# First FFN of a two-layer kernel in fp32r high and low parts, with work moved between the engines

## The chip, the cores and the metric

The kernel runs on the eight cores of one Trainium2 chip. Each core computes two of the sixteen samples on its own, with no exchange between the cores. The metric is the device time of the slowest core, in microseconds (us).

## What is computed

```python
x = x + tanh(g_xattn[0]) * L0_xattn(layernorm(x), ctx)
x = x + tanh(g_ffn[0])   * L0_ffn(layernorm(x))
x = x + tanh(g_xattn[1]) * L1_xattn(layernorm(x), ctx, ctx)
x = x + tanh(g_ffn[1])   * L1_ffn(layernorm(x))
# x: 16 x 64 x 512, layernorm over the 512
# L0_ffn: x @ kernel + bias + LoRA terms, kernel 512 x 512 in fp32
# L1_ffn: x @ w.T + bias, w = int8 weights times a scale per block of 64
```

L0_xattn is one softmax attention over the 512 positions of a sample (64 channels), L1_xattn has eight heads.

## The kernel before

A core holds its two samples as 128 rows (2 x 64) of 512 numbers. The four stages run once, one behind the other, without loops over tiles; almost every operand is one SBUF tile of 128 x 512, or `[128, 4, 128]` when it is transposed in four column blocks k. The order of work is written out by hand: one instruction list for each engine, and one semaphore for each step. SyncE (SP) issues nearly all loads at the start, in the order `pack_a`, `x_in`, `pack_b`, `bv0_row`, four `lora_ab`, `xt_in`, `kern`, ..., `pack_c`, `q_scale`.

- TensorE starts with dummy matmuls (`keep_warm`, L402), then `m = Wq'Wk` from `pack_a` (64 rows, L409 and L410), the folded query (L418), the scores in natural order (L426, contraction over the 97 rows of `qa` and `ca`), from which VectorE takes row maxima (L686). `max_row` (L433) transposes them, and ScalarE writes them into row 96 of `qa`. Then come the transposed scores (L440, L441), exponentials on ScalarE (L321), and weighted values (L456) that end at `num_ready`.
- VectorE scales the result by a reciprocal (`rec`, L707) and adds it to the input: `x1t` (L711), four blocks for each sample. LoRA matrices are mixed on TensorE (L502), copied (`a_rows`, `b_stack`, `a_t`), and VectorE sums the FFN kernel over its rows (`kern_half` L727, `kern_sum` L729), from which the share of the mean in layernorm is taken off (`u0`, L521, L543, copied into row 64 of `b_stack` by ScalarE, L351).
- The first FFN multiplies `x1t` with `kern` as fp32 (L524, 4 blocks x 2 halves of 256 columns) and adds the LoRA part (L527). TensorE also transposes `x1t` back into bank 4 (L534). VectorE takes its statistics (L747), adds eps, GpSimd (POOL) takes the inverse root (L857), VectorE forms `y0` (L751) and then `x2` in two halves (L761) with statistics (L764). The inverse root number 2 on POOL gives `wq1_s` (L770), which TensorE needs for the second attention (L575).
- The int8 weights of the second FFN become `w1`: blocks 1 and 2 on POOL (L902), 0 and 3 on VectorE (`dequantise`, L737). ScalarE rounds each to `w1_hi` in fp32r (`weight_high`, L356), POOL forms the rest `w1_lo` (`weight_low`, L896). `x3t_hi` and `x3t_lo` are the parts of the moving data there, and three products of parts (L640) stand for one fp32 product.
- `tg` holds the tanh of the four gates. `wo1_g`, `bo_g`, `bq1_s` are scaled small weights (L742 to L744), `tg_rstd` (L691) scales the value projection.
- At the end VectorE forms `y3c` (L843) and `x4` (L848) in two halves, and each half is stored.

Of the kernel before, what the change touches and what calls it, by code (L numbers as in the profile page):

```python
# [10 lines left out]
F32 = mybir.dt.float32  # L11
F32R = mybir.dt.float32r
# [21 lines left out]
QROWS = MAX_ROW + 1  # L34
# [29 lines left out]
def flamingo_pair(nc, a, out):  # L64
    with ExitStack() as ctx:
# [21 lines left out]
        pack_a = sb("pack_a", [C, A_COLS])  # L87
# [62 lines left out]
        x1t = sb("x1t", [P, KC, P])  # L150

# [68 lines left out]
        x1_ready, y0_done = sem("x1_ready"), sem("y0_done")  # L220
        f0_ready, x2_done, x2b_done = sem("f0_ready"), sem("x2_done"), sem("x2b_done")
# [57 lines left out]
        def _(act):  # L279
# [27 lines left out]
            A(tg[:], gates, ACT.Tanh).then_inc(tg_done, 1)  # L307
            act.wait_ge(tr_done, 1)
# [24 lines left out]

            act.wait_ge(q_in, 16)
# [18 lines left out]
            def weight_high(k):  # L353

                act.wait_ge(*w1_made[k])
                A(w1_hi[:, k, :], w1[:, k, :], ACT.Copy).then_inc(w1_hi_done, 1)  # L356

            for k in W_ORDER:
                weight_high(k)
# [32 lines left out]
        def _(pe):  # L392
# [13 lines left out]

            pe.wait_ge(pack_a_in, 16)
# [66 lines left out]
            keep_warm(3, 1)  # L474
# [48 lines left out]
            def under_kernel(h, k):  # L523
                return mm(f0_part[h], x1t[:, k, :], kern[:, k, FFN_PART[h]], start=(k == 0), stop=False)  # L524
# [5 lines left out]
            pe.wait_ge(x1t_done, KC + 1)  # L530
            under_kernel(0, 0)
# [19 lines left out]
            for k in range(1, KC):  # L551
                under_kernel(1, k)
# [49 lines left out]
            keep_warm(2, 2)  # L602
# [56 lines left out]
        def _(dve):  # L659
# [53 lines left out]

# [272 lines left out]
```

## Time and profile before

| | us |
|---|---|
| median of three runs | 54.58 (54.4 to 54.72) |
| the profiled execution, its time | 54.63 |
| its span, slowest core (7) | 52.8 |
| spans of the eight cores | 50.4 to 52.8 |
| TensorE busy | 47.9 (91% of the span) |
| VectorE, ScalarE, GpSimd busy | 31.1, 24.1, 20.0 |

The span of a core runs from its first to its last instruction; the profiled execution has 1.83 us around it. The page gives shares of the span by engine, a chain of the work that ended last, groups of instructions by line, and transfers. In the chain TensorE has 66%, VectorE 7%, the load of `pack_a` 7%, POOL 6%. Busy shares are averages over stages; which wait ends last in a stage is read from the chain and from the timeline.

### The profile page before, as it was taken

How to read it: one execution, taken by the hardware profiler on the slowest of the kernel's cores; microseconds unless marked ns; L12 is line 12 of the kernel's file. 1: busy time of each engine (PE TensorE's matmuls, PEld its weight loads, DVE VectorE, ACT ScalarE, POOL GpSimd, SP SyncE). 2: the span in 40 equal slices, each digit the busy share in tenths (PEclk: the TensorE clock that was granted, in tenths of full speed). 3: DMA queues.
4: the chain of work that ended last, by engine and by line, in shares of the span. 5: the costliest groups of instructions: out<-in, count | busy, mean ns of one | idle time of the engine just before them, and what ended most of it. 6: DMA issues, size and time to landing. Idle time of an engine off the chain costs nothing.

```text
span 52.8 us, 1003 instructions; the slowest of 8 cores (50.4 to 52.8 us)
## 1 busy us (share of the span) xinstructions
PE 47.9 (91%) x382; PEld 34.9 (66%) x382; DVE 31.1 (59%) x73; ACT 24.1 (46%) x53; POOL 20.0 (38%) x27
## 2 busy tenths in 40 slices
PE   4998999999999999999994999999889999999900
PEld 2335437639779898669982968893277759769700
DVE  2403972999802000754999896499457591599830
ACT  1907249754797076900009059704635953250000
POOL 5601703799206300000399230990489000284000
PEclk9999999999999999999999999999999999999999
DMA  0497898999989999993000000000000000000022
GB/s 0 79 366 56 325 341 164 313 369 202 264 329 267 243 315 369 383 378 161 6 0 0 0 0 0 12 6 0 0 0 0 0 6 0 12 0 0 0 101 98
DMA packets 2965, 6.82 MB, mean 129 GB/s; under 512 B 816, under 2 KB 1392, under 8 KB 2704
## 3 DMA queue, kind: packets, MB, share of 16 engines
q1 hardware_dynamic: 2672, 6.36, 40.8%
q10 hardware_dynamic: 288, 0.39, 2.5%
q8 instruction: 3, 0.05, 0.4%
q14 instruction: 2, 0.02, 0.1%
HBM read 6.49 MB, written 0.26 MB: 128 GB/s over the span
## 4 chain that ended last, share of the span: by engine, by line
PE 66%; DVE 7%; DMA 7%; POOL 6%; issue 5%; ACT 3%; DVEq 0%; POOLq 0%
PE banks L456 10%; DMA pack_a<-in_pack_a 7%; PE banks L640 6%; PE banks L426 5%; PE banks L402 5%; POOL w_lo L896 5%; PE banks L440 4%; PE banks L418 4%; PE banks L441 4%; PE banks L502 4%; PE banks L608 3%; DVE kern_sum L729 3%; PE banks L575 2%; PE banks L616 2%; DVE kern_half L727 2%
## 5 line engine op out<-in xcount | busy, mean ns | idle before, releaser
L402 PE MATMUL banks<-const-bfloat16-1.0 128*128 128x512 bf16 (+1 forms) x20 | 7.6, 484 | 0.8 <-PEq L982 0.8
L456 PEld LDWEIGHTS banks<-v,prob 128*128 128x128 f32 x64 | 7.7, 192 | 0.7 <-issue 0.4
L456 PE MATMUL banks<-v,prob 128*128 128x65 f32 x64 | 7.9, 274 | 0.0
L902 POOL TENSOR_TENSOR w<-q_f,q_scale 128x512 f32<-128x512 f32 x2 | 3.4, 1736 | 8.4 <-DMA q_scale<-in_q_scale 8.4
L896 POOL TENSOR_TENSOR w_lo<-w,w_hi 128x512 fp32r<-128x512 f32 x4 | 5.0, 1270 | 1.8 <-ACT w_hi L356 1.4
L321 ACT ACTIVATE prob<-banks 128x512 f32<-128x512 f32 (+1 forms) x6 | 4.2, 739 | 2.8 <-PE banks L441 2.7
L686 DVE TENSOR_REDUCE neg_max<-banks 128x2 f32<-128x1024 f32 x4 | 4.7, 1215 | 1.2 <-PE banks L426 1.2
L402 PEld LDWEIGHTS banks<-const-bfloat16-1.0 128*128 128x128 bf16 x20 | 2.1, 117 | 4.5 <-issue 4.3
L857 POOL TENSOR_TENSOR rstd<-var_eps,neg_half 128x1 f32<-128x1 f32 x4 | 2.2, 555 | 5.4 <-DVE var_eps L669 5.4
L524 PE MATMUL banks<-kern,x1t 128*128 128x256 f32 x16 | 4.1, 390 | 0.1
L524 PEld LDWEIGHTS banks<-kern,x1t 128*128 128x128 f32 x16 | 2.9, 189 | 0.9 <-issue 0.6
L440 PE MATMUL banks<-qa,ca 97*128 97x512 f32 x8 | 3.4, 429 | 0.0
L916 POOL TENSOR_TENSOR y<-x,bias_g 128x256 f32<-128x256 f32 x2 | 1.4, 731 | 4.9 <-DVE x L815 4.9
L356 ACT ACTIVATE w_hi<-w 128x512 fp32r<-128x512 f32 x4 | 2.3, 621 | 2.1 <-DVE w L737 2.1
L707 DVE RECIPROCAL rec<-banks 128x4 f32<-128x4 f32 x2 | 0.4, 176 | 5.0 <-PE banks L456 5.0
L426 PE MATMUL banks<-ca,qa 97*128 97x512 f32 x8 | 3.2, 567 | 0.0
L441 PE MATMUL banks<-qb,cb 128*128 128x512 f32 x8 | 3.2, 396 | 0.0
L876 POOL TENSOR_TENSOR qb<-q_full,qa 64x512 fp32r<-64x512 f32 x2 | 2.6, 1276 | 1.2 <-ACT q_full L298 1.1
L426 PEld LDWEIGHTS banks<-ca,qa 97*128 97x128 f32 x8 | 2.1, 289 | 0.8 <-issue 0.4
L339 ACT ACTIVATE a_sum<-banks 64x1 f32<-64x1 f32 x1 | 0.2, 164 | 5.3 <-PE banks L517 5.3
L891 POOL TENSOR_TENSOR xbt<-xt_in,bv_g 128x512 f32<-128x512 f32 x1 | 1.3, 1272 | 2.9 <-DVE bv_g L702 2.9
L871 POOL TENSOR_TENSOR cb<-ctx,ca 64x512 fp32r<-64x512 f32 x1 | 1.3, 1257 | 2.9 <-ACT ca L287 2.9
(134 smaller groups left out, 99.8 us busy)
## 6 DMA issues: line engine op xcount, KB each, us to landing
lora_ab<-in_lora_ab SPq DMA_DIRECT2D x4, 512.0 KB, 8.0
kern<-in_kern SPq DMA_DIRECT2D x1, 1024.0 KB, 13.6
q_scale<-in_q_scale SPq DMA_DIRECT2D x1, 1024.0 KB, 15.1
bias_rows<-in_bias_rows SPq DMA_DIRECT2D x1, 512.0 KB, 13.6
pack_c<-in_pack_c SPq DMA_DIRECT2D x1, 321.0 KB, 14.3
ctx<-in_ctx ACTq DMA_DIRECT2D x1, 256.0 KB, 3.5
x_in<-in_x SPq DMA_DIRECT2D x1, 256.0 KB, 3.7
xt_in<-in_xt SPq DMA_DIRECT2D x1, 256.0 KB, 10.5
```

The lines of the kernel that those rows point to most:

```text
L321: A(prob[:, b, 2 * g + j.start:2 * g + j.stop, :], pair(b, g)[:, j, :], ACT.Exp).then_inc(exp_done, 1)
L402: mm(bank[b][:, 0:width], idle_stationary, idle_moving[:, 0:width], start=True, stop=True)
L426: last = mm(pair(b, g)[:, j, :], qa[:, b, cols(2 * g + j)], ca[:, b, :], start=True, stop=True)
L440: mm(pair(b, g)[:, j, :], ca[:, b, cols(c)], qa[:, b, :], start=True, stop=False)
L441: last = mm(pair(b, g)[:, j, :], cb[:, b, cols(c)], qb[:, b, :], start=False, stop=True)
L456: last = mm(bank[b][:, k * V1C:k * V1C + V1C], prob[:, b, c, cols(k)], v0[:, c, b, :], start=(c == 0 and k == 0), stop=(c == KC - 1 and k ...
L524: return mm(f0_part[h], x1t[:, k, :], kern[:, k, FFN_PART[h]], start=(k == 0), stop=False)
L640: done = mm(f1_part[h], moved[:, k, :], part[:, k, FFN_PART[h]], start=(first and k == 0), stop=(last and k == KC - 1))
L686: v.tensor_reduce(neg_max[:, b, 2 * g:2 * g + 2], pair(b, g)[:], AX.X, ALU.max, negate=True).then_inc(max_done, 1)
L876: g.tensor_tensor(qb[C:P, b, :], q_full[:, b, :], qa[0:C, b, :].bitcast(F32), ALU.subtract).then_inc(qb_lo_done, 1)
L896: g.tensor_tensor(w1_lo[:, k, :], w1[:, k, :], w1_hi[:, k, :].bitcast(F32), ALU.subtract).then_inc(w1_lo_done, 1)
L902: g.tensor_tensor(w1[:, k, :], q_f32[:, k - 1, :], q_scale[:, k, :], ALU.mult).then_inc(w1_pool_done, 1)
```

## The change

- `pack_a`, `qa` and `ca` get 128 rows in place of 64, 97 and 97; what is new is zero in `pack_a` and `qa` (a memset on POOL that comes first there, and TensorE waits for it) and one in `ca`.
- `tg_rstd` moves from VectorE, between two row maxima, to ScalarE.
- `kern_half` and `kern_sum` move on VectorE from behind `a_t` to ahead of the first reciprocal. `wo1_g`, `bo_g`, `bq1_s` move ahead of the second reciprocal. `dequantise(3)` moves from between the halves of `x2` to ahead of both.
- The first FFN is computed from `x1t_hi`, `x1t_lo`, `kern_hi`, `kern_lo`: four ScalarE roundings of `kern`, one of `x1t`, four POOL subtractions, one VectorE subtraction, and 24 fp32r matmuls of 256 columns in place of 8 fp32 ones. ScalarE rounds the first `w1` block ahead of `x1t_hi`, and the others behind `b_stack`.
- On POOL the inverse root 1 comes behind the first `w1_lo`, and the inverse root 2 behind all four.
- One dummy less of three ahead of `max_row`, two less ahead of `mix_heads`, and one of 512 columns becomes 256.
- `y3c` and `x4` alternate by halves.

```diff
-QROWS = MAX_ROW + 1
+QROWS = P
-        pack_a = sb("pack_a", [C, A_COLS])
+        pack_a = sb("pack_a", [P, A_COLS])
@@ scalar
+            A(tg_rstd[:], tg[:, GX0:GX0 + 1], ACT.Copy, scale=rstd[0][:]).then_inc(tr_done, 1)
...
+            act.wait_ge(kern_in, 16)
+            for k in range(KC):
+                A(kern_hi[:, k, :], kern[:, k, :], ACT.Copy).then_inc(kern_hi_done, 1)
...
+            weight_high(W_ORDER[0])
+            act.wait_ge(x1t_done, 2 * KC)
+            A(x1t_hi[:], x1t[:], ACT.Copy).then_inc(x1t_hi_done, 1)
@@ tensor
+            pe.wait_ge(pack_a_zero, 1)
...
-            keep_warm(3, 1)
+            keep_warm(2, 1)
...
-            def under_kernel(h, k):
-                return mm(f0_part[h], x1t[:, k, :], kern[:, k, FFN_PART[h]], start=(k == 0), stop=False)
+            def under_kernel(h, moved, part, first=False):
+                for k in range(KC):
+                    mm(f0_part[h], moved[:, k, :], part[:, k, FFN_PART[h]], start=(first and k == 0), stop=False)
...
+            pe.wait_ge(x1t_hi_done, 1)
+            pe.wait_ge(kern_hi_done, KC)
+            under_kernel(0, x1t_hi, kern_hi, first=True)
+            pe.wait_ge(kern_lo_done, KC)
+            under_kernel(0, x1t_hi, kern_lo)
+            pe.wait_ge(x1t_lo_done, 1)
+            under_kernel(0, x1t_lo, kern_hi)
...
-            keep_warm(2, 2)
...
-            keep_warm(1, 2)
+            keep_warm(1, 2, T // 2)
@@ vector
+            dve.wait_ge(x1t_hi_done, 1)
+            v.tensor_tensor(x1t_lo[:], x1t[:], x1t_hi[:].bitcast(F32), ALU.subtract).then_inc(x1t_lo_done, 1)
             dve.wait_ge(x1_ready, 1)
             v.bn_stats(stats[1][:, 0, :], bank[4]).then_inc(bn_done[1], 1)
...
             dequantise(0)
+            dequantise(3)
@@ gpsimd
+            g.memset(pack_a[C:P, :], 0.0).then_inc(pack_a_zero, 1)
...
+            for k in range(KC):
+                pool.wait_ge(kern_hi_done, k + 1)
+                g.tensor_tensor(kern_lo[:, k, :], kern[:, k, :], kern_hi[:, k, :].bitcast(F32), ALU.subtract).then_inc(kern_lo_done, 1)
...
+            weight_low(0)
             inverse_root(1)
-            weight_low(0)
             weight_low(1)
-            inverse_root(2)
-            pool.wait_ge(wq1_done, 1)
             weight_low(2)
             weight_low(3)
+            inverse_root(2)
```

VectorE around the second reciprocal and the statistics of `x1`, before (`w` is a dequantised block):

```order
L724 COPY a_t<-banks 128x2x2x32
L727 TENSOR_TENSOR kern_half<-kern 128x1024
L729 TENSOR_TENSOR kern_sum<-kern_half 128x512
L707 RECIPROCAL rec<-banks 128x4
L711 SCALAR_TENSOR_TENSOR x1t<-banks,rec,xbt 128x64 x4
L742 TENSOR_SCALAR wo_g<-pack_c,tg 128x64
L743 TENSOR_SCALAR bo_g<-pack_c,tg 128x1
L744 TENSOR_SCALAR bq_s<-pack_c 128x128
L747 BN_STATS stats<-banks 128x6
```

and after the change:

```order
L741 COPY a_t<-banks 128x2x2x32
L744 TENSOR_SCALAR wo_g<-pack_c,tg 128x64
L745 TENSOR_SCALAR bo_g<-pack_c,tg 128x1
L746 TENSOR_SCALAR bq_s<-pack_c 128x128
L720 RECIPROCAL rec<-banks 128x4
L724 SCALAR_TENSOR_TENSOR x1t<-banks,rec,xbt 128x64 x4
L758 TENSOR_TENSOR x1t_lo<-x1t,x1t_hi 128x512
L761 BN_STATS stats<-banks 128x6
```

The kernel sums are gone from ahead of the reciprocal, and the subtraction for `x1t_lo`, which waits for ScalarE, now stands ahead of the statistics.

POOL from the input sum `xbt` on, before (`w` is a dequantised block, `w_lo` its low part):

```order
L891 TENSOR_TENSOR xbt<-xt_in,bv_g 128x512
L902 TENSOR_TENSOR w<-q_f,q_scale 128x512 x2
L857 TENSOR_TENSOR rstd<-var_eps,neg_half 128x1
L896 TENSOR_TENSOR w_lo<-w,w_hi 128x512 x2
L857 TENSOR_TENSOR rstd<-var_eps,neg_half 128x1
L896 TENSOR_TENSOR w_lo<-w,w_hi 128x512 x2
```

and after the change:

```order
L905 TENSOR_TENSOR xbt<-xt_in,bv_g 128x512
L909 TENSOR_TENSOR kern_lo<-kern,kern_hi 128x512 x4
L920 TENSOR_TENSOR w<-q_f,q_scale 128x512 x2
L914 TENSOR_TENSOR w_lo<-w,w_hi 128x512
L869 TENSOR_TENSOR rstd<-var_eps,neg_half 128x1
L914 TENSOR_TENSOR w_lo<-w,w_hi 128x512 x3
L869 TENSOR_TENSOR rstd<-var_eps,neg_half 128x1
```

Four subtractions stand ahead of the dequantising, and the inverse root that releases the second attention stands behind the last `w_lo`.

ScalarE behind its last exponentials, after the change; before, no row of `kern_hi` or `x1t_hi` was there, and all four roundings of `w` stood behind `b_stack`:

```order
L343 ACTIVATE kern_hi<-kern 128x512 x4
L346 ACTIVATE q_f<-q_words 128x512 x2
L349 ACTIVATE a_sum<-banks 64x1
L353 ACTIVATE bias_g<-bias_rows,tg 128x512 x2
L358 ACTIVATE w_hi<-w 128x512
L362 ACTIVATE x1t_hi<-x1t 128x512
L364 ACTIVATE zt<-banks 65x128
L368 ACTIVATE b_stack<-banks 1x128 x4
L358 ACTIVATE w_hi<-w 128x512 x3
```

`x1t_hi`, on which TensorE and VectorE now wait, has five large operations ahead of it here.

## Rows read from the trace of the kernel before

**Rows 1.** Spans by core: microseconds from first to last instruction, mean granted clock.

```profile
core 7: 52.8 us, clock 1.000
```

**Rows 2.** Chain that ended last, core 7: start us, us, what.

```profile
25.50 1.14 DVE kern_half L727
...
26.67 1.65 DVE kern_sum L729
...
37.52 0.56 POOL rstd L857
...
46.92 3.15 PE banks L640 x24
```

**Rows 3.** Timeline of core 7, start: start us, us, engine, line, op, out<-in, count [idle before].

```profile
4.49 0.69 PE L409 MATMUL banks<-pack_a 64*128 64x65 f32 x2
...
5.77 1.97 PE L418 MATMUL banks<-ctx,m_sb 64*65 64x256 f32 x8
...
10.80 0.83 PE L402 MATMUL banks<-const-bfloat16-1.0 128*128 128x512 bf16 x3
...
11.66 0.60 PE L433 MATMUL banks<-pack_b,neg_max 128*1 128x128 f32 x4
```

**Rows 4.** Timeline of core 3, TensorE, the same stretch.

```profile
5.12 1.08 PE L418 MATMUL banks<-ctx,m_sb 64*65 64x256 f32 x8
...
10.14 0.60 PE L433 MATMUL banks<-pack_b,neg_max 128*1 128x128 f32 x4 [0.24 <-DVE neg_max L686]
```

**Rows 5.** Transfers: issue row of the timeline of core 7.

```profile
5.84 0.44 SPq L266 DMA_DIRECT2D kern<-in_kern  x1
```

**Rows 6.** DMA issues: size in KB, microseconds from issue to landing.

```profile
kern<-in_kern SPq DMA_DIRECT2D x1, 1024.0 KB, 13.6
```

**Rows 7.** Timeline of core 7, 21 to 22 us.

```profile
21.15 0.18 DVE L707 RECIPROCAL rec<-banks 128x4 f32<-128x4 f32 x1 [4.96 <-PE banks L456]
21.28 1.15 ACT L336 ACTIVATE q_f<-q_words 128x512 f32<-128x512 int8 x2
21.37 0.86 DVE L711 SCALAR_TENSOR_TENSOR x1t<-banks,rec,xbt 128x64 f32<-128x64 f32 x4
```

**Rows 8.** Timeline of core 7, 25 to 32 us.

```profile
25.10 2.00 PE L456 MATMUL banks<-v,prob 128*128 128x65 f32 x16
...
26.01 3.44 POOL L902 TENSOR_TENSOR w<-q_f,q_scale 128x512 f32<-128x512 f32 x2 [8.38 <-DMA q_scale<-in_q_scale]
...
27.76 1.32 ACT L343 ACTIVATE bias_g<-bias_rows,tg 128x512 f32<-128x512 f32 x2
...
30.01 0.70 DVE L747 BATCH_NORM_STATS2 stats<-banks 128x6 f32<-128x512 f32 x1 [0.26 <-PE banks L534]
...
31.24 1.14 ACT L351 ACTIVATE b_stack<-banks 1x128 f32<-1x128 f32 x4
...
31.91 0.68 DVE L737 TENSOR_TENSOR w<-q_words,q_scale 128x512 f32<-128x512 int8 x1
```

**Rows 9.** Timeline of core 1, the same kernel sum beside another POOL time.

```profile
26.44 0.69 DVE L729 TENSOR_TENSOR kern_sum<-kern_half 128x512 f32<-128x512 f32 x1
```

**Rows 10.** Timeline of core 7, 31 to 38 us.

```profile
31.19 0.56 POOL L857 TENSOR_TENSOR rstd<-var_eps,neg_half 128x1 f32<-128x1 f32 x1 [1.74 <-DVE var_eps L669]
...
33.11 2.50 POOL L896 TENSOR_TENSOR w_lo<-w,w_hi 128x512 fp32r<-128x512 f32 x2 [1.36 <-ACT w_hi L356]
...
33.37 1.46 PE L524 MATMUL banks<-kern,x1t 128*128 128x256 f32 x6
...
34.53 1.63 DVE L737 TENSOR_TENSOR w<-q_words,q_scale 128x512 f32<-128x512 int8 x1
```

**Rows 11.** Timeline of core 7, end.

```profile
43.02 1.73 PE L608 MATMUL banks<-wo_g,prob1n 64*64 64x64 f32 x32
...
48.64 0.88 DVE L843 SCALAR_TENSOR_TENSOR y3c<-banks,shift_g,y 128x256 f32<-128x256 f32 x2
...
50.17 0.48 DVE L848 SCALAR_TENSOR_TENSOR x<-banks,rstd_g,y3c 128x256 f32<-128x256 f32 x1 [0.23 <-PE banks L640]
```

More of the change, by code:

```diff
@@ L150, in flamingo_pair @@
         x1t = sb("x1t", [P, KC, P])
+        x1t_hi, x1t_lo = sb("x1t_hi", [P, KC, P], F32R), sb("x1t_lo", [P, KC, P], F32R)
+        kern_hi, kern_lo = sb("kern_hi", [P, KC, T], F32R), sb("kern_lo", [P, KC, T], F32R)
         gate_select = sb("gate_select", [P, LORA_PARTS, R])
@@ L257, in _ @@
         def _(sp):
-            sp.dma_start(pack_a[:], a["pack_a"]).then_inc(pack_a_in, 16)
+            sp.dma_start(pack_a[0:C, :], a["pack_a"]).then_inc(pack_a_in, 16)
             sp.dma_start(x_in[:], a["x"]).then_inc(x_inn, 16)
@@ L315, in shift_row @@
                 act.wait_ge(row_ready, b + 1)
-                A(qa[MAX_ROW:QROWS, b, :], bank[4 * b][0:1, :], ACT.Copy).then_inc(row_done, 1)
+                A(qa[MAX_ROW:MAX_ROW + 1, b, :], bank[4 * b][0:1, :], ACT.Copy).then_inc(row_done, 1)
             def exponentials(b, g, parts):
@@ L351, in _ @@
                 A(b_stack[LROWS:LROWS + 1, cols(k)], bank[6][R * k:R * k + 1, 0:P], ACT.Copy, scale=-1.0).then_inc(u0_done, 1)
[L353 to L359, printed above, removed]
+            weight_high(W_ORDER[1])
+            weight_high(W_ORDER[2])
+            weight_high(W_ORDER[3])
             act.wait_ge(mv_done[2], 1)
@@ L550, in _ @@
             under_lora(0)
-            for k in range(1, KC):
-                under_kernel(1, k)
+            under_kernel(1, x1t_hi, kern_hi, first=True)
+            under_kernel(1, x1t_hi, kern_lo)
+            under_kernel(1, x1t_lo, kern_hi)
             under_lora(1)
@@ L712, in add_attention @@
                                        in1=xbt[:, k, rows(b)], op0=ALU.mult, op1=ALU.add).then_inc(x1t_done, 1)
+            dve.wait_ge(kern_in, 16)
+            v.tensor_tensor(kern_half[:], kern[:, 0:2, :], kern[:, 2:4, :], ALU.add).then_inc(kern_added, 1)
+            dve.wait_ge(kern_added, 1)
+            v.tensor_tensor(kern_sum[:], kern_half[:, 0, :], kern_half[:, 1, :], ALU.add).then_inc(kern_added, 1)
             reciprocal(0)
@@ L725, in _ @@
                           bank[2][:, 0:2 * LROWS].rearrange("p (j h r) -> p j h r", j=2, h=2)).then_inc(a_done, 1)
-            dve.wait_ge(kern_in, 16)
-            v.tensor_tensor(kern_half[:], kern[:, 0:2, :], kern[:, 2:4, :], ALU.add).then_inc(kern_added, 1)
-            dve.wait_ge(kern_added, 1)
-            v.tensor_tensor(kern_sum[:], kern_half[:, 0, :], kern_half[:, 1, :], ALU.add).then_inc(kern_added, 1)
+            dve.wait_ge(pack_c_in, 16)
+            v.tensor_scalar(wo1_g[:], wo1_t, tg[:, GX1:GX1 + 1], None, ALU.mult).then_inc(wo1_done, 1)
+            v.tensor_scalar(bo_g[:], bo_col, tg[:, GX1:GX1 + 1], None, ALU.mult).then_inc(bo_done, 1)
+            v.tensor_scalar(bq1_s[:], bq1_row, float(E) ** -0.5, None, ALU.mult).then_inc(bq1_done, 1)
             reciprocal(1)
```

27 lines of the change are left out of this document (9 added, 18 removed).

## The prediction

> **What bounds the kernel now.** I read the spans of the cores first. The slowest is core 7 with 52.8 us, and the time is 1.83 above that, 54.63 [rows 1]. The chain of waits of core 7 runs through TensorE for nearly the whole of the first attention. It leaves TensorE in the first FFN for `kern_half` and `kern_sum` on VectorE, comes to the inverse root 2 on POOL at 37.52, and ends with the last 24 products [rows 2]. Three sights from the timeline set the argument.
>
> First, the start. On core 7 the query products (L418) take 1.97 and `max_row` starts at 11.66 [rows 3]; on core 3 they take 1.08 and it starts at 10.14 [rows 4]. The granted clock reads 1.00 in both, but the same eight instructions take nearly twice as long, so core 7 is still at 1.2 GHz there and core 3 at 2.4. This is 1.5 us of the difference between a slow and a quick core.
>
> Second, VectorE and POOL get in each other's way. `kern_sum` takes 1.65 in the chain of core 7 while POOL multiplies from 26.01 on [rows 2, 8]; on core 1, where the weight scales land later, the same instruction takes 0.69 [rows 9]. `dequantise` takes 0.68 beside an idle POOL [rows 8] and 1.63 beside `w_lo` [rows 10]. Both engines slow down in turn: the two POOL products take 3.44 there [rows 8], against 2.50 for two `w_lo` [rows 10], all of them 128x512 with two operands. So each behaves as if it waits until the other's instruction is over. The Trainium skill says the same (SBUF — State Buffer, Who interferes with whom): a VectorE instruction with two SBUF inputs and a POOL instruction that reads SBUF exclude each other, and the later one waits in full. By that rule no overlap of the two saves anything; the rows agree: 0.69 grows to about 1.65.
>
> Third, `x1t` of sample 1 is only begun at about 28.2, when `kern_sum` ends, although its sums were ready at 27.10 (25.10 + 2.00) [rows 2, 8].
>
> **The change part by part**, for core 7, in the times of its own trace.
>
> Zero rows. The number of columns stays, so I take no change. The memset is a third operation of a POOL that is idle until 5; TensorE needs `pack_a` at 4.49 [rows 3]. If the wider rows bring the clock up earlier this is worth up to 1.5, a rival below.
>
> Front. One dummy less is 0.22 of the 10.80 to 11.66 stretch [rows 3], and `tg_rstd` no longer stands between two maxima. Taken: -0.2 from `max_row` on (0 to -0.22). Everything up to the attention's end moves with it: its sums are now ready at 26.90.
>
> Kernel sums. `kern` lands at 5.84 + 13.6 = 19.4 [rows 5, 6]. VectorE waited 4.96 before the first reciprocal at 21.15 [rows 7], so the sums run from 19.45 to 19.45 + 1.2 + 0.69 = 21.35. The first reciprocal is 0.4 later than 20.95, and what follows it waits for the LoRA mix anyway: hidden, and 0.4 if not. The second reciprocal can start at 26.94 in place of 28.2: the four additions start 0.2 behind it and take 0.86 [rows 7], so `x1t` is whole at 28.0. This alone would be worth 1.2. The three small scalings fit into the 1.4 ahead of it.
>
> Rounding of `x1t`. What is late next is ScalarE. Its `bias_g` pair starts behind `a_sum`, which waits for TensorE: 27.56 to 28.88, 0.2 less than in [rows 8]. Then the first `w_hi` and `x1t_hi`, each about 0.6 (two conversions of this size take 1.15 [rows 7]; with their overlap I take 1.07 for both): `x1t_hi` ends at 29.95. The first `w_hi` needs a block from POOL: four `kern_lo` follow the roundings that start at 21.1, each 1.25 [rows 10], from 21.75 to 26.75, then two products to 29.25; block 1 is there at 28.0. So it is not late, and the four roundings of `kern` (2.3) fit between 21.1 and the `a_sum` at 27.5.
>
> `x1t_lo`. VectorE reaches it at 28.0, waits till 29.95, and the statistics stand behind it. Alone it takes 0.69 [rows 9]. But POOL starts the first `w_lo` when the first `w_hi` is done, at 29.44, and holds it until 30.69. So `x1t_lo` ends at 30.69 + 0.57 = 31.26 (30.65 if nothing excludes them), and the statistics start at 31.2 in place of 30.01 [rows 8]: +1.2, where the kernel sums had bought -1.2 on `x1t`.
>
> POOL and VectorE up to the second attention. The inverse root 1 started 1.18 after the statistics [rows 8, 10]: now 32.4 to 32.95. POOL then starts the second `w_lo` (its `w_hi` is ready by 32: `zt` 0.3, the `b_stack` copies 1.14 [rows 8], one rounding), 32.9 to 34.15. `dequantise(0)` comes at 33.1 and is shut out until 34.15: ends 34.7, as the 1.63 case [rows 10]. ScalarE rounds it by 35.4. POOL does the last two `w_lo` from 35.45 to 37.95 (2.50, [rows 10]). Only then comes the inverse root 2: 37.95 against 37.52 [rows 2], **+0.43**. VectorE is just ahead of this: `dequantise(3)` ends at 35.35, one half of `x2` with its statistics is some 0.95, and from the end of the old `dequantise(3)` (36.16) to the inverse root it was 1.36: 37.65.
>
> The matmuls. Six of the sixteen fp32 records take 1.46 with one tail of about 0.38, or 0.216 each [rows 10]: 3.46 for all. The 24 products of the second FFN take 3.15 with the tail, 0.12 each [rows 2]: 2.88. So 0.6 is saved on TensorE. It is worth nothing here, since TensorE hands over its second half at about 34.0, before VectorE is free at 35.35.
>
> Tail. Without the two dummies, `mix_heads` can start at 42.78 in place of 43.02 [rows 11], but its second half waits for VectorE, so -0.1 is taken (0 to -0.24). At the end `x4` half 1 was released by TensorE; now `y3c` half 1 starts only behind `x4` half 0. That pair went 0.88 for two, a pitch of 0.4, [rows 11], so `x4` half 1 starts at about 50.37 in place of 50.17: +0.2 (0 to +0.4).
>
> Sum: the front is inside the +0.43. 54.63 + 0.43 - 0.1 + 0.2 = 55.16. The profiled execution is 0.05 above the median of 54.58, so I forecast **55.1**, 0.9% slower. Its own range, with each block found or missed by half a POOL instruction, is 54.85 to 55.8.
>
> **The rivals.**
>
> A, the engines get past each other. If `x1t_lo` and `dequantise(0)` are not shut out, statistics start at 30.55, `dequantise(0)` ends at 33.1, the last two `w_lo` at 36.3, and the inverse root 2 is 1.2 earlier than now. That gives 54.58 - 1.2 + 0.1 = 53.5. For it speaks the 1.2 that `x1t` gains, against it that POOL has a ready `w_lo` at each of the two places. It decides when ScalarE ends `x1t_hi` before 29.4, or POOL is late.
>
> B, the clock rises earlier. The products of `pack_a` (0.69 for L409) [rows 3] work on 64 of 128 rows, and on core 7 they do not bring the clock up. With 128 rows they might; then core 7 is like core 3, 1.5 earlier, and the latest quick core decides. On it the scales can land as late as here (26.0) while the rest is 1.5 earlier, so POOL starts late and half of the gain is lost: 55.1 - 0.7 = 54.4, at best 53.7. Against it: the query products, 1.97 long, keep 64 rows. The skill (TensorE: Matmul & The Clock Gate, What happens when you issue a matmul) says that the row count does not matter to a weight load's time; by that the zero rows are worth 0 in themselves, and the sum stays.
>
> C, the clock falls. TensorE has nothing between about 37.4 and the inverse root's end at 38.5, but for a dummy. If the clock drops to 1.2 GHz, the following stage of the second attention, some 2 us of matmuls, doubles: 57. Before, there were pauses of only 0.4, so no row shows it.
>
> D, the sums of `kern` come too late (landing after 20.5 on a core), and delay the LoRA mix copies: 55.5.
>
> **How the numbers follow.** About 0.27 us (0.5%) is what a measurement can tell from no change: faster is below 54.31, slower above 54.85. The main case has 0.50, A 0.17, B 0.20, C 0.04, D 0.04, and 0.05 is left for an operation that I mis-sized without a sign. A is faster. Of B I give a third to faster, a half to the same. A main case that comes out 0.3 better is also the same. So faster 0.26, same 0.19, slower 0.55. The range 53.8 to 55.8 leaves out C and the outer parts of A and B.
>
> **What would show it.** Right: `x1t` whole near 28.0 but `x1t_lo` started near 30 and longer than 1; bank 4's statistics about 31.2; a long `dequantise(0)` and a short one; POOL going from `w_lo` straight to the inverse root 2 near 37.95; L418 still near 1.97 on some cores; the last `x4` behind `y3c`. Wrong: `x1t_lo` of 0.7 and `dequantise(0)` of 0.7 (A); all cores with L418 near 1.08 (B); scores of the second attention at twice their durations (C). Most of all I would be wrong if ScalarE reached `x1t_hi` by 29.

## The result and the profile after

The changed kernel takes 56.2 us (median; 55.76 to 57.06) against 54.65 of the kernel before on the same chip. The ratio is 1.027, 95% interval 1.018 to 1.037: slower, though not surely by more than 2%. The sign is the one forecast. The size is not: 55.1 was forecast with a range up to 55.8. (Every kernel here spreads by some per cent from run to run, mostly with the moment at which each core's TensorE clock rises and whether it falls again, so medians and cores are compared below, not single times, and a ratio with an interval compares undisturbed runs alone.)

The profiled execution takes 56.09, and its slowest core is core 0. Spans by core, with the mean granted clock:

```profile
core 0: 54.2 us, clock 0.962
core 1: 54.2 us, clock 0.964
core 2: 54.1 us, clock 0.937
core 3: 53.2 us, clock 0.963
core 4: 52.2 us, clock 1.000
core 5: 53.3 us, clock 0.936
core 6: 53.0 us, clock 1.000
core 7: 53.2 us, clock 1.000
```

Five cores have a clock under 1, where all but one had 1.000 before (core 1 had 0.993). And no core is quick any more: before, the spans were 50.4 to 52.8. The page of the slowest core, its TensorE row and the granted clock in 40 slices of 1.36 us:

```profile
PE 46.1 (85%) x385; PEld 34.4 (63%) x386; DVE 32.7 (60%) x73; ACT 26.9 (50%) x59; POOL 24.6 (45%) x32
...
PE   4999988999999999999992699991399999999700
...
PEclk9999999999999999999999999999965599999997
```

The clock falls behind slice 28, where TensorE was busy for a tenth of the time. (PE is TensorE's matmuls, PEld its weight loads, DVE is VectorE, ACT is ScalarE; a digit is tenths of a slice.) The chain that ended last on core 0 (start us, us, what) has the whole middle of the kernel in it; it answers to [rows 2]:

```profile
12.12 14.69 DMA q_scale<-in_q_scale
...
26.94 1.27 POOL w L920
...
28.24 0.63 ACT w_hi L358
28.87 0.53 ACT x1t_hi L362
...
29.42 1.80 DVE x1t_lo L758
31.22 0.62 DVE stats L761
...
32.32 0.57 POOL rstd L869
...
33.04 1.64 DVE w L754
...
34.70 0.64 ACT w_hi L358
...
35.41 2.49 POOL w_lo L914 x2
37.91 0.52 POOL rstd L869
...
38.45 0.30 DVE wq_s L783
```

Before, this chain ran through TensorE and met POOL only at 37.52. Now it starts with the weight scales and never leaves VectorE, ScalarE and POOL until 38.7. On cores 1, 3 and 5 POOL goes straight from the last `kern_lo` to that product, at 26.0 to 26.7, so there the scales are not what it waits for. Either way a core that starts early gains nothing: `wq_s` starts at 37.3 to 38.5 on all eight cores.

The timeline of core 0 at the pause ahead of the second attention and behind it; the bracket is the idle time before and its releaser:

```profile
38.79 1.16 PE L593 MATMUL banks<-wq_s,x_neg 128*128 128x128 f32 x8 [1.95 <-DVE wq_s L783]
...
40.31 1.19 PE L602 MATMUL banks<-k1b,q 64*64 64x64 f32 x32
...
41.42 2.01 PE L615 MATMUL banks<-w_hi,ones_r 128*128 128x512 f32 x4
```

The 1.95 is too long by one dummy, of which the trace of core 0 has the weight load and not the matmul; core 1 has both:

```profile
36.77 0.10 PEld L415 LDWEIGHTS banks<-const-bfloat16-1.0 128*128 128x128 bf16 x1 [0.33 <-DVE x L776]
```

```profile
36.82 0.39 PE L415 MATMUL banks<-const-bfloat16-1.0 128*128 128x512 bf16 x1
```

From that weight load to the first product it is 2.02 on core 0 and 2.01 on core 1, so the pause is 1.62 on both (slice 28 above lacks this dummy too). Core 6 reads 1.95 for the same reason. Pauses below are given without this error. The groups behind the pause on core 7, whose clock stayed:

```profile
38.69 1.16 PE L593 MATMUL banks<-wq_s,x_neg 128*128 128x128 f32 x8 [1.62 <-DVE wq_s L783]
...
40.00 0.85 PE L602 MATMUL banks<-k1b,q 64*64 64x64 f32 x32
...
40.78 1.21 PE L615 MATMUL banks<-w_hi,ones_r 128*128 128x512 f32 x4
```

And the windows of core 0: stretch, its length, TensorE's busy time and matmuls, granted clock, DMA share, GB/s.

```profile
38.00:39.00 1.00, 0.21 (x1) 1.00 0.00 0
39.00:40.00 1.00, 1.00 (x9) 0.91 0.00 0
40.00:41.00 1.00, 1.00 (x25) 0.50 0.03 8
41.00:42.00 1.00, 1.00 (x20) 0.50 0.00 0
42.00:43.00 1.00, 1.00 (x4) 0.50 0.00 0
43.00:44.00 1.00, 1.00 (x6) 0.89 0.00 0
```

Granted 0.50 is 1.2 GHz. It lasts from 39.8 to about 43 and begins after the pause, while the products already run. From the start of `wq_s` to the start of the last `x4` it is 13.0 to 13.1 on core 0 (38.45 to 51.45), 1 (38.48 to 51.47), 2 (38.40 to 51.50) and 3 (37.51 to 50.49), and 12.2 on the three cores without a fall: 4 (37.32 to 49.55), 6 (38.10 to 50.34) and 7 (38.35 to 50.58). Core 5 fell earlier, at 26.5 to 33.3, and needs 12.4; core 2 fell at 25.7 to 29.1 as well. Before it was 12.1 on all eight (12.07 on core 7). So a fall there costs 0.77 in this execution, and what the change did to this stretch otherwise is +0.16.

### The profile page after: what moved, and what is told of

The parts are those of the page before. It is cut to its first block, busy times and chain, and to the rows that moved or that the text cites. A ratio compares the mean times of both kernels' runs of the same rounds, so it can differ in the third digit from the quotient of the medians.

```text
span 54.2 us, 1021 instructions; the slowest of 8 cores (52.2 to 54.2 us)
## 1 busy us (share of the span) xinstructions
PE 46.1 (85%) x385; PEld 34.4 (63%) x386; DVE 32.7 (60%) x73; ACT 26.9 (50%) x59; POOL 24.6 (45%) x32
## 3 DMA queue, kind: packets, MB, share of 16 engines
q1 hardware_dynamic: 2672, 6.36, 38.7%
## 4 chain that ended last, share of the span: by engine, by line
DMA 27%; SPq 20%; PE 20%; DVE 12%; POOL 9%; ACT 4%; issue 3%; DVEq 0%; POOLq 0%
DMA q_scale<-in_q_scale 27%; SPq L268 5%; POOL w_lo L914 5%; PE banks L656 4%; PE banks L615 4%; DVE x1t_lo L758 3%; DVE w L754 3%; PE banks L625 3%; SPq L274 2%; POOL w L920 2%; ACT w_hi L358 2%; PE banks L593 2%; PE banks L602 2%; POOL rstd L869 2%; DVE x L860 2%
## 5 line engine op out<-in xcount | busy, mean ns | idle before, releaser
L909 POOL TENSOR_TENSOR kern_lo<-kern,kern_hi 128x512 fp32r<-128x512 f32 x4 | 5.2, 1333 | 3.2 <-ACT kern_hi L343 3.2
L415 PE MATMUL banks<-const-bfloat16-1.0 128*128 128x512 bf16 (+1 forms) x15 | 5.9, 516 | 0.8 <-PEq L999 0.8
L728 DVE TENSOR_TENSOR kern_half<-kern 128x1024 f32<-128x1024 f32 x1 | 1.2, 1224 | 4.2 <-DMA kern<-in_kern 4.2
L454 PE MATMUL banks<-qa,ca 128*128 128x512 f32 x8 | 3.4, 429 | 0.0
L758 DVE TENSOR_TENSOR x1t_lo<-x1t,x1t_hi 128x512 fp32r<-128x512 f32 x1 | 1.8, 1803 | 2.6 <-ACT x1t_hi L362 2.6
L920 POOL TENSOR_TENSOR w<-q_f,q_scale 128x512 f32<-128x512 f32 x2 | 2.5, 1266 | 1.4 <-DMA q_scale<-in_q_scale 1.4
L593 PE MATMUL banks<-wq_s,x_neg 128*128 128x128 f32 x8 | 1.2, 288 | 1.9 <-DVE wq_s L783 1.9
L440 PE MATMUL banks<-ca,qa 128*128 128x512 f32 x8 | 2.4, 423 | 0.4 <-ACT q_full L302 0.4
L539 PE MATMUL banks<-kern_hi,x1t_hi 128*128 128x256 f32 x8 | 1.6, 319 | 1.0 <-ACT x1t_hi L362 1.0
L754 DVE TENSOR_TENSOR w<-q_words,q_scale 128x512 f32<-128x512 int8 x2 | 2.2, 1155 | 0.0
```

Of the source, the lines that this page charges most:

```text
L415: mm(bank[b][:, 0:width], idle_stationary, idle_moving[:, 0:width], start=True, stop=True)
L454: mm(pair(b, g)[:, j, :], ca[:, b, cols(c)], qa[:, b, :], start=True, stop=False)
L754: v.tensor_tensor(w1[:, k, :], q8[:, k, :], q_scale[:, k, :], ALU.mult).then_inc(w1_dve_done, 1)
L758: v.tensor_tensor(x1t_lo[:], x1t[:], x1t_hi[:].bitcast(F32), ALU.subtract).then_inc(x1t_lo_done, 1)
L909: g.tensor_tensor(kern_lo[:, k, :], kern[:, k, :], kern_hi[:, k, :].bitcast(F32), ALU.subtract).then_inc(kern_lo_done, 1)
L920: g.tensor_tensor(w1[:, k, :], q_f32[:, k - 1, :], q_scale[:, k, :], ALU.mult).then_inc(w1_pool_done, 1)
```

## The experiments

What is counted in some of them: a core of a run with a mean granted clock under 0.98 is called a core with a fall. The kernel before has 26 in its 488 cores of 61 runs. An "early" fall is one at 24 to 34 us, the "later" one is that behind the pause ahead of `wq_s`, from 37 on.

**1. Fill the pause** (seven dummies where TensorE waits for the end of `x2`):

```diff
+            keep_warm(7, 6)
             pe.wait_ge(x2_done, 2)
             keep_warm(1, 7)
```

> The changed kernel with seven more dummies of 512 columns on TensorE, in the pause ahead of the second attention. Theory 1 (the part of the loss that I did not foresee is the clock, which falls after the 1.9 us pause ahead of wq_s): the granted clock stays at 1.00 behind 38 us on all cores, L618's group takes about 1.2 and not 1.9 for four, and the time is 0.8 to 1.0 us below the changed kernel's 56.2, at 55.2 to 55.4. Theory 2 (the loss lies in the wider moves themselves and the clock falls by chance): the time stays at 56.0 to 56.3.

55.9 median of six runs between 54.53 and 68.0 (the next to the highest is 58.14); the profiled execution 55.19. No core falls behind 37, and all eight need 12.2 to 12.4 from `wq_s` to the last `x4`. But cores 2, 6 and 7 fall at 26 to 31. The later fall is gone with the pause, as theory 1 has it, and this one execution comes at its time; the median does not, and the traces show the early fall, which the change also brought.

**2. The inverse root 2 ahead of the last two `w_lo`:**

```diff
             weight_low(1)
+            inverse_root(2)
+            pool.wait_ge(wq1_done, 1)
             weight_low(2)
             weight_low(3)
-            inverse_root(2)
```

> The changed kernel with the inverse root 2 on POOL ahead of the last two w_lo, as it was before. Theory 1 (POOL's queue sets the start of the second attention): wq_s starts right behind var_eps, some 0.5 to 0.6 us earlier than 38.4 on the cores where POOL was the last, the pause of TensorE shrinks from 1.6-1.95 to about 1.2, and if the clock then holds, the time falls by 0.5 to 1.5, to 54.7 to 55.7. Theory 2 (VectorE is the bound there as well): no more than 0.2 is gained, 56.0.

56.14 (55.87 to 57.02). From the statistics to `wq_s` it is 6.9 in place of 7.3, so the place on POOL is worth 0.4; VectorE's own work is close behind. The pause is still 1.1 to 1.25 on seven cores, and cores 1, 5, 6 and 7 fall at 37 to 42, each behind a pause of 1.24 or 1.25; cores 2 and 3, with the same pause, do not. The time is what neither theory gave for its case: 0.4 was gained at `wq_s` and nothing in the median.

**3. Only the moved kernel sums**, on the kernel before (`kern_half` and `kern_sum` ahead of the first reciprocal):

> The kernel before with the kernel sums alone moved ahead of the first reciprocal on VectorE. Theory 1 (these sums stood on the path on the slowest cores): the second reciprocal starts some 1.0 us earlier on cores where it was shut out by POOL and 0.1 to 0.2 on the others, and the slowest core gains: 53.6 to 54.2 against 54.6. Rival (x1t comes earlier but dequantise(3) between the halves of x2, or POOL, takes it back): within 0.3 of 54.6.

53.57 (52.65 to 54.05) where the kernel before took 54.58. No core of 32 falls, and the second reciprocal comes at 25.5 to 26.0. This part of the change lowers the median by 1.0 here; in numbers 10 and 18, together with dummies taken out, by 0.5 to 0.7.

**4. Only the zero rows:**

```diff
-QROWS = MAX_ROW + 1
+QROWS = P
...
-        pack_a = sb("pack_a", [C, A_COLS])
+        pack_a = sb("pack_a", [P, A_COLS])
...
+            pe.wait_ge(pack_a_zero, 1)
...
+            g.memset(pack_a[C:P, :], 0.0).then_inc(pack_a_zero, 1)
```

> The kernel before with zero rows alone: pack_a, qa and ca on 128 rows. Theory 1 (rows do not matter to the clock's rise): two to four of eight cores still run the query products (L418) in about 1.97, max_row starts beyond 11 on them, the time is 54.4 to 54.8. Rival (wider products bring the clock up sooner): at most one core with 1.97, the slowest core is 1 us shorter, 53.4 to 53.9.

54.97 (52.86 to 56.81, 12 runs). In the profiled execution L418 takes 1.3 or less on all eight cores, but 14 of the 96 cores have a fall, against 5 of 104 of the kernel before on that chip. The median is 0.4 above that kernel's 54.58, and yet the ratio is 0.981 (0.965 to 0.997): four of the twelve runs, at 52.9 to 53.5, are quicker than the best of the kernel before. So the zero rows may quicken the start and bring falls; neither theory's time came.

**5. Dummies in all three pauses** (ahead of the products of `x1t_hi`, of `x1t_lo`, and of `wq_s`):

> The changed kernel with dummies in all three pauses of TensorE: three while it waits for x1t_hi, two while it waits for x1t_lo, seven ahead of the second attention. The run with the last seven alone had no fall behind 37 us, but falls at 26 to 30 us on three cores. Theory 1 (both falls of the clock follow the pauses that the parts of x1t brought): no core below 0.98 behind 15 us, and the time is that of my main case, 55.0 to 55.3. Theory 2 (the fall at 26 us has another cause, the small LoRA products ahead of it): some cores still fall at 26 to 30 us, time 55.4 to 56.

56.34 (55.55 to 56.99) on a chip on which the kernel before moved between 52.73 and 57.01. Only 6 of 32 cores have a fall, yet it isn't quicker: the dummies leave the chain through POOL and VectorE as it is. And they cost where a core is late for another reason: core 1 has an early fall, TensorE is behind, the eight dummies run from 38.37 to 40.29, and the first product starts 1.6 behind `wq_s` (38.53) in place of 0.34, so this core needs 13.4 to the last `x4` with its clock at 1.00. Of the time this number says little on such a chip; it lies above both theories.

**6. The first FFN in fp32 as before, with all other moves of the change:**

> The changed kernel with the first FFN as fp32 again: no parts of kern and x1t, all other moves kept. Theory 1 (the parts are what costs, through ScalarE, VectorE and the clock; the moved kernel sums alone are worth 1 us): statistics of x1 start within 0.3 of the last x1t and its transpose, no fall of the clock, 53.4 to 54.0. Theory 2 (POOL's new order, inverse root 2 behind all w_lo, and the first w_lo ahead of inverse root 1 cost as much): 54.5 to 55.5.

57.76 (56.06 to 59.29), the slowest of the set but one and above both theories. Core 7, timeline:

```profile
27.01 0.70 DVE L749 BATCH_NORM_STATS2 stats<-banks 128x6 f32<-128x512 f32 x1 [0.88 <-PE banks L543]
...
30.12 1.27 POOL L898 TENSOR_TENSOR w_lo<-w,w_hi 128x512 fp32r<-128x512 f32 x1 [2.25 <-ACT w_hi L355]
31.35 0.55 POOL L857 TENSOR_TENSOR rstd<-var_eps,neg_half 128x1 f32<-128x1 f32 x1
```

The statistics are ready 4 us earlier than in the changed kernel, and the inverse root 1 stands idle behind a `w_lo` whose `w_hi` comes late from ScalarE. The pause ahead of the first product is 1.8 on all eight cores, behind another of 0.8 ahead of the last dummy; all eight fall between 37 and 45, and from `wq_s` to the last `x4` it is 13.0 to 14.4. So the FFN in parts is not needed for a late `wq_s` nor for the fall behind it: with the order on POOL and ScalarE of the change, both come without it.

**7. `x1t_lo` behind `y0`**, so that the statistics no longer wait for `x1t_hi`:

```diff
-            dve.wait_ge(x1t_hi_done, 1)
-            v.tensor_tensor(x1t_lo[:], x1t[:], x1t_hi[:].bitcast(F32), ALU.subtract).then_inc(x1t_lo_done, 1)
             dve.wait_ge(x1_ready, 1)
...
+            dve.wait_ge(x1t_hi_done, 1)
+            v.tensor_tensor(x1t_lo[:], x1t[:], x1t_hi[:].bitcast(F32), ALU.subtract).then_inc(x1t_lo_done, 1)
             dve.wait_ge(rstd_done[1], 1)
```

> The changed kernel with one step moved: x1t_lo on VectorE behind the statistics and y0 and no longer ahead of them. Theory 1 (the statistics stood behind a wait for ScalarE and then behind POOL): bank 4's statistics start at 28.3 to 28.9 in place of 30.0 to 31.2, wq_s comes 0.5 to 1.2 earlier, the pause ahead of it is shorter, 54.8 to 55.6. Rival (TensorE's second half and POOL's queue take it back): wq_s within 0.3 of before, 56.

55.27 (53.62 to 56.97). The statistics come at 26.9 to 28.7 in place of 31.2, `wq_s` at 35.7 to 37.4 on seven cores, and none falls behind 37 (core 5 is late, with statistics at 31.1 and `wq_s` at 39.7). Three cores fall at 24 to 34. The place of one line thus brings `wq_s` forward by 1 to 2, and the median is 0.9 under the 56.2 of the changed kernel; the two were not measured on one chip, so the last figure is rough.

**8 and 10. The parts that looked good, on the kernel before:** the kernel sums, the two dummies ahead of `mix_heads` gone and the last one halved; twice, on two chips.

> The kernel before with the kernel sums moved ahead of the first reciprocal, the two dummies ahead of mix_heads gone and the last dummy halved; nothing of the FFN's parts, no alternation of y3c and x4. Theory 1: 0.9 to 1.0 from the sums and 0.1 to 0.15 from the dummies, 53.4 to 53.6, ratio 0.978 to 0.984. Rival (the dummies keep the clock up): some cores below 0.98 behind 42 us, and no gain over the sums alone.

> Again the kernel before with the kernel sums moved and three dummies fewer in the second attention (the run of e8_best, whose chip was unsteady for the kernel before). Theory: 53.4 to 53.9, ratio 0.975 to 0.985 to the kernel before. Rival (its gain was the chip's): ratio 0.99 to 1.0.

53.83 (53.58 to 53.95) and 53.78 (53.53 to 56.31, 11 runs). On the second chip the kernel before took 54.45 (52.63 to 56.58, 21 runs). One core of 136 has a fall. Against the kernel before this is 0.7 less in the median. But the lowest run of the kernel before (52.63) is under all of these, and the ratio is 1.002 (0.996 to 1.008) on that chip, 1.013 (1.003 to 1.023) on the first. So this version has the better median, and a better best case is not shown.

**9. The changed kernel again**, on that chip:

> The changed kernel as it is, once more, beside the others of this batch. Theory (a fall of the clock behind the pause ahead of wq_s adds 0.8 to what the queues add): on the cores whose clock is low at 39 to 43 us the stretch from wq_s to the last x4 is about 13.0, on the others 12.2, and the time is 55.8 to 56.3, 2.2 to 3.2% above the kernel before. If the earlier 56.2 was an accident of its chip: 55.1 and a ratio of 1.01.

56.66 (56.04 to 57.13) against 54.45, a ratio of 1.053 (1.041 to 1.065), so the first result was no accident of its chip; falls at 38 to 43 on cores 0, 2 and 4, where the stretch behind `wq_s` is 13.0 to 13.4 against 12.2, and at 25 to 32 on 2, 5 and 6. 25 of 40 cores have a fall.

**11. Number 10 with zero rows:**

> e10_sums_dummies with zero rows in addition. The looks so far: without zero rows the query products took 1.1 or 2.0 us on a core and nothing between; with them many cores took 1.2 to 1.8. Theory 1 (the wider pack_a products bring the clock up in the middle of the query products on cores that else stay low until 9 us): hardly a core at 2.0, and the slowest core gains 0.3 to 1.0: 52.7 to 53.3. Rival (chance of the phase): same time as e10 within 0.2, and cores at 2.0 as often.

54.35 (53.0 to 55.08), +0.57 over number 10 on the same chip, with L418 at 2.0 on three cores and 8 falls in 88 cores against 1 in 88. In the median the zero rows are no gain, and they come with more falls.

**12 and 14. The changed kernel with mended queues** (`x1t_hi` ahead of the first `w_hi`, `x1t_lo` behind `y0`, both inverse roots ahead of the `w_lo` that held them, `dequantise(3)` and `y3c` at their old places, three dummies in each of two pauses), with and without zero rows:

> The changed kernel with the FFN's parts kept and the queues mended: x1t_hi ahead of the first w_hi on ScalarE, x1t_lo behind y0 on VectorE, inverse root 1 ahead of the first w_lo and inverse root 2 ahead of the last two on POOL, dequantise(3) between the halves of x2, y3c not alternated, six dummies more in two pauses. Theory 1 (the parts lost by where they stood, not by what they are): statistics at 27 to 28.6, wq_s at 35 to 36.5, no fall of the clock ahead of it, 52.8 to 53.8, as good as or better than the version without parts. Theory 2 (five conversions, five subtractions and their waits cost more than the 0.6 us that TensorE saves wherever they stand): 54.0 to 55.0.

> The kernel with the mended queues without the zero rows. Theory P: falls at 24 to 34 us on 2 to 4 cores, spans 50.5 to 51.5 us on cores without a fall and 52 to 54 us on cores with one, time about 55.5 us or more. Theory Z: no falls before 37 us, all spans at 50.5 to 51.5 us, time 53.5 to 54.2 us, level with the kernel that has the kernel sums and the dummies alone.

57.25 (55.73 to 58.31) and 55.42 (53.74 to 57.67, four runs). Without zero rows its profiled execution has spans of 50.0 to 51.9, level with number 10, and no fall before 50. So the parts need not lengthen the chain where their queues are in order. What remains are the early falls: 27 of 56 cores with zero rows, 4 of 32 without (but 14 of 40 in number 17). Number 12 lies above both theories, number 14 between them.

**13. The changed kernel without zero rows:**

> The changed kernel without the zero rows, everything else as changed. Theory P (the two-part FFN and its queues let the clock fall, the zero rows have no part in it): falls at 24 to 34 us on 2 to 4 of 8 cores as in the changed kernel, falls at 37 to 44 us on 2 to 4 cores, query products at 1.1 or 2.0 us and nothing between, time 55.5 to 56.5 us. Theory Z (short contraction rows and their absence change the TensorE clock: the zero rows make the falls): no core falls at 24 to 34 us, time 54.5 to 55.3 us.

56.51 (55.91 to 57.3). 33 of 48 cores have a fall; in the profiled execution cores 0, 3 and 6 at 38 to 44 and 1 and 5 at 26 to 31. Both kinds of fall come without the zero rows.

**15. The pause alone**: number 10, its FFN in fp32, with three unused maxima ahead of `wq_s`:

```diff
+            v.tensor_reduce(late[:, 0:1], y0[:], AX.X, ALU.max)
+            v.tensor_reduce(late[:, 1:2], y0[:], AX.X, ALU.max)
+            v.tensor_reduce(late[:, 2:3], y0[:], AX.X, ALU.max)
```

> The kernel with the moved kernel sums and fewer dummies, with three maxima of a 128x512 tile on VectorE (about 0.6 us each, result unused) ahead of the wq_s scaling: the FFN as before, only TensorE's pause ahead of the second attention is longer by about 1.8 us. Theory pause (the clock falls because TensorE stands still for 2 us or more): falls at 37 to 44 us on about half of the cores, on these 0.8 us more from wq_s to the fourth x4, time 53.8 + 1.8 + 0.8 = 56.4 us. Rival (the fall needs the two-part products ahead of the pause): no falls, time 53.8 + 1.8 = 55.6 us.

56.75 (56.16 to 57.31). Seven of eight cores fall between 37 and 44 in the profiled execution, 29 of 32 over all runs; number 10 had 1 in 88. Core 0, timeline and windows:

```profile
37.58 1.79 PE L576 MATMUL banks<-wq_s,x_neg 128*128 128x128 f32 x8 [2.46 <-DVE wq_s L773]
```

```profile
38.00:39.00 1.00, 1.00 (x7) 0.50 0.00 0
39.00:40.00 1.00, 1.00 (x12) 0.50 0.00 0
40.00:41.00 1.00, 1.00 (x33) 0.50 0.00 0
41.00:42.00 1.00, 1.00 (x4) 0.83 0.00 0
42.00:43.00 1.00, 1.00 (x6) 1.00 0.00 0
```

From `wq_s` to the last `x4` the seven need 12.8 to 13.1 and core 5, without a fall, 12.0. (The 2.46 again has the missing record of a dummy in it; the pause is 2.1 to 2.2 on all eight cores.) This is the cleanest result of the study: a longer pause of TensorE, with its own instructions as they were, brings the fall, and it costs 0.7 to 1.1. Why core 5 kept its clock behind the same pause stays open.

**16. Fill without zero rows** (numbers 1 and 13 together):

> The changed kernel with seven dummy products in the pause ahead of the second attention and without the zero rows. Counted over all runs of a kernel, the cores whose mean granted clock is under 0.98 (a fall somewhere) are so far 25 of 40 for the changed kernel, 21 of 48 with the seven dummies, 33 of 48 without the zero rows. Theory: the pause makes the falls behind 37 us and the zero rows most of those at 25 to 31 us, so that without both at most 15% of the cores fall and the time is 54.5 to 55.2 us (the main case of the prediction). Rival: the two-part products make the early falls, then 35% or more of the cores fall and the time is 55.5 to 56.3 us.

58.24 (56.72 to 61.38): both expectations missed the time. No fall begins behind 37 in the profiled execution, as expected. But 24 of 48 cores have a fall, some runs have cores at 0.83, and two cores fall at 24, after a pause of 0.92 and 1.02 for `a_rows`; on the second of them TensorE is so late that the filled pause starts the first product at 41.82, 1.8 behind `wq_s`. The rival holds in so far as the zero rows aren't needed for the early falls.

**17. Number 14 with the third dummy ahead of `max_row` back; 18. number 10 with it taken away:**

> The mended kernel without zero rows, with the third dummy behind the maxima put back, as it was before. If the missing dummy at about 10 us lets some cores fall at 25 to 31 us (4 of 32 cores fell with it missing), at most 1 core in 32 falls and the time is 53.6 to 54.0 us; if the dummy has no part in it, about one core in eight falls as before and the median stays at 54.5 to 55.5 us.

> The kernel with moved kernel sums and fewer dummies, with the third dummy behind the maxima taken away as well: all the dummies of the change, no zero rows, no FFN in parts. If that dummy has a part in the early falls, 3 to 8 of 32 cores fall and the median is 54.3 to 55 us; if not, at most 1 of 32 (1 of 88 with the dummy) and the median is 53.6 to 54.0 us.

56.02 (55.83 to 57.92) with 14 of 40 cores, and 53.9 (52.57 to 53.95) with none of 40. Putting the dummy back did not bring fewer falls, and taking it away brought none; 56.02 is above what either theory gave. Number 17 shows how one kind of early fall begins, on core 1:

```profile
19.60 1.23 DVE L729 TENSOR_TENSOR kern_half<-kern 128x1024 f32<-128x1024 f32 x1 [5.25 <-DMA kern<-in_kern]
20.31 5.86 POOL L910 TENSOR_TENSOR kern_lo<-kern,kern_hi 128x512 fp32r<-128x512 f32 x4 [2.66 <-ACT kern_hi L343]
20.86 1.67 DVE L731 TENSOR_TENSOR kern_sum<-kern_half 128x512 f32<-128x512 f32 x1
...
22.45 0.17 DVE L721 RECIPROCAL rec<-banks 128x4 f32<-128x4 f32 x1
...
23.89 0.33 PE L522 MATMUL banks<-pack_b,a_rows 64*128 64x64 f32 x2 [0.83 <-DVE a_rows L738]
```

`kern_sum` is shut out by the new `kern_lo`, the reciprocal is late by 2 us against core 5 of the same execution (20.46), TensorE waits 0.83 for `a_rows`, and its clock is granted at 0.50 from 24.5 to 31.4. The core's last `x4` starts at 51.38, against 48.17 on core 6, whose first reciprocal is as late (22.19) and which did not fall. Number 12 has such a pair too: reciprocals at 22.56 and 22.60 on cores 0 and 4, a fall on core 0 alone, last `x4` at 51.41 and 48.59. So this early fall costs 2.8 to 3.2. In the profiled executions of numbers 7, 9, 12, 16 and 17 a pause of 0.6 to 1.7 for `a_rows` is followed by it on all seven cores that have one. The shorter early fall, at 26 to 31 without such a pause, costs little where POOL and VectorE set the time: in number 1 the three cores with it start their last `x4` at 49.87 to 50.72, the other five at 49.52 to 50.39.

## Why the prediction was wrong in size

**What held.** The main case's chain came as worked out, on core 1 (late front) within 0.1 at each place:

| | forecast | core 1 | core 0 |
|---|---|---|---|
| second reciprocal | 26.94 | 26.89 | 25.79 |
| `x1t_lo` starts | 29.95 | 29.91 | 29.42 |
| statistics | 31.2 | 31.19 | 31.15 |
| inverse root 1 | 32.4 | 32.36 | 32.32 |
| `dequantise(0)` | 33.1 | 33.09 | 33.04 |
| inverse root 2 | 37.95 | 37.91 | 37.87 |
| `wq_s` (forecast: the root's end) | 38.5 | 38.48 | 38.45 |

It rests on VectorE and POOL shutting each other out. Core 0 of the changed kernel:

```profile
29.39 1.29 POOL L914 TENSOR_TENSOR w_lo<-w,w_hi 128x512 fp32r<-128x512 f32 x1
29.42 1.80 DVE L758 TENSOR_TENSOR x1t_lo<-x1t,x1t_hi 128x512 fp32r<-128x512 f32 x1 [2.57 <-ACT x1t_hi L362]
```

On core 0, which starts early, it was not `bias_g` on ScalarE that set the time of `w_hi` and `x1t_hi`, as the prediction had it, but the landing of the weight scales: ScalarE stood for 0.82 until POOL's first product was done at 28.21. That this core arrives with the late one is luck of the forecast.

`x1t_lo` came 0.03 behind `w_lo` and took 1.80 = 1.26 of waiting + 0.54 of its own; `kern_sum` with the same two operands takes 0.69 alone [rows 9]. The Trainium skill (SBUF — State Buffer, Who interferes with whom) says that the two exclude each other, and the trace agrees. Rival A did not come: the sign named for it, ScalarE at `x1t_hi` by 29, did (28.77), but POOL was as early.

**The tail** was forecast at -0.1 and +0.2, and the stretch behind `wq_s` is +0.16 on cores without a fall. The last two halves:

```profile
49.67 0.48 DVE L860 SCALAR_TENSOR_TENSOR x<-banks,rstd_g,y3c 128x256 f32<-128x256 f32 x1 [0.30 <-PE banks L656]
50.07 0.47 DVE L856 SCALAR_TENSOR_TENSOR y3c<-banks,shift_g,y 128x256 f32<-128x256 f32 x1
50.58 0.48 DVE L860 SCALAR_TENSOR_TENSOR x<-banks,rstd_g,y3c 128x256 f32<-128x256 f32 x1
```

(core 7). They are 0.91 apart, with `y3c` between, as the sum had it.

**The step that failed** is rival C: "the clock falls", with a chance of 0.04 and a price that took it to 57, left out of the sum and of the range. The prediction had both its pieces, a TensorE pause "between about 37.4 and the inverse root's end" and the remark that pauses before were short. It then went by the absence of a row and not by the lengthening of the pause. Both pieces were also mis-sized: the pause forecast is 1.1 and the measured one 1.62, since TensorE's last dummy ended at 37.2 and the first product waits for `wq_s` as well; and the 0.4 of before is that of core 7, where core 4 had 1.02 and core 5 0.81, without a fall. The runs show in its place: with pauses of 1.6 to 2.2 the clock fell on 25 of 35 cores (the changed kernel twice, numbers 6, 13 and 15), with 1.24 or 1.25 on four of six (number 2), and with the pause filled or under 0.8 on none of 64 at this place (numbers 1, 5, 7, 12, 14, 16, 17, 18). The price was wrong in the other direction: 0.77, and not the doubled stage that gave 57: the clock is low for some 3 us only, and L602 and L615 lose 0.34 and 0.80 there (core 0 against 7), not all of it on the path. In the profiled execution the last `x4` starts at 51.45, where the sum had 50.17 + 0.43 - 0.1 + 0.2 = 50.70; the 0.75 between is the fall. Filling the pause took the fall away (number 1), and a pause alone brought it (number 15), so this cause is shown. The other 0.2 between 55.16 and the execution's 56.09 lies behind the last `x4` and is not explained.

**Why a core's even chance is a certainty for the time.** Before, one or two cores were late and the others had over 1 us in hand. POOL's first product at 26 to 27 and the POOL and VectorE chain behind it made all eight about equally late at `wq_s`. Each may then fall, and the time is that of the slowest. With 4 of 8 falling in one execution, a run without any is rare. The prediction worked with one core and carried over its sum.

**Rival D and the kernel sums.** "The sums run from 19.45 to 21.35" held on core 0 (18.70 to 20.64), but not where `kern` lands a little later: on core 5 the sums start at 19.58, sooner than the 20.5 of the rival, `kern_sum` took 1.67 beside `kern_lo`, and the first reciprocal came at 22.44. The term "hidden, and 0.4 if not" left out the POOL instructions that the same change puts there, although the same rule was applied further down. Number 17 shows what follows from it: the price of 55.5 for this rival had no fall of the clock in it.

**Rival B.** The zero rows do something to the start: without them L418 took 1.1 or 2.0 and nothing between, with them also 1.2 to 1.8. The medians show no gain of time: numbers 10 and 11 differ by 0.57 the wrong way, and number 4 is 0.4 above the kernel before, though its ratio of 0.981 speaks for a quicker start. The rival is neither shown nor ruled out.

**What stays open.** Kernels with the FFN in parts have early falls (24 to 31) even where TensorE has no pause of 0.5 or more ahead of them, as core 1 of number 13. Over all runs, kernels without parts, zero rows or an added pause have 27 falls in 696 cores (26 of 488 in the kernel before, 1 of 208 in numbers 3, 8, 10 and 18, where the kernel sums are moved); those with zero rows alone 22 in 184 (4 and 11). With the parts and the later pause filled or short it is 67 of 176 with zero rows (1, 5, 7, 12) and 42 of 120 without (14, 16, 17). So the parts come with many more falls; the zero rows with some more where there are no parts (8 of 88 against 1 of 88 on one chip), and with no clear difference beside them. What in the parts does it wasn't settled, beyond the late `a_rows` of number 17. The two fp32 matmuls of `kern` and `x1t` that stood between the small products at 26 to 29 are gone there; putting other work in their place wasn't tried.

## What to carry to other kernels

When a change makes TensorE wait longer, the clock behind the wait is a term of the sum, to be priced from the durations at the low level, even if no row of the kernel before shows a fall. Read the wait on every core and not on the slowest alone, and look at the weight loads for a matmul whose record is missing. With eight cores ask also how many of them the change makes equally late: what strikes one core in two then strikes every run. And where VectorE and POOL exclude each other, check each new POOL instruction against every VectorE instruction on its path; here one place (`x1t_lo` ahead of the statistics) cost about 1 us, and the moved kernel sums, good for the median by 0.5 to 1.0 alone, met the new `kern_lo` on some cores.

## What the hardware did that was not expected

- The granted clock can fall after the pause is over: on core 0 TensorE stood for 1.62 until 38.79, and 0.50 is granted from about 39.8 to 43, while it is busy without a gap. In number 6, on core 4, it falls inside the pause, at 37.4, and the first product comes at 38.5.
- Cores with the same pause differ: 1.62 on cores 0, 1 and 3 with a fall, 1.62 on cores 4, 6 and 7 without.
- An early fall lasts longer after the pause at 23: 24.5 to 31.4 on core 1 of number 17, against 26 to 29.4 on core 1 of number 13, where no pause was seen. The long one costs 2.8 to 3.2, about four times the later one.
- A few dozen zero rows of an operand change nothing in the number of instructions or columns, and yet L418 takes times between those of the two clock levels.
